# Dummy transposes on TensorE at the start of seven stages and inside the recurrence stage

## The edit

Dummy transposes (`keep_warm(nc, m, bank, n)`: n of them into a PSUM bank, with no wait) are added on TensorE: at the start of seven stages, 20 to 36 of them, in front of the first rows' transposes; 8 or 10 behind these; and at three places of the recurrence stage, the last of which has a wait for the channels' readers in front of it. Nothing else is changed.

```diff
@@ -1341,6 +1341,8 @@
                         mm.then_inc(chan_mm.sem, 1)
 
             def to_tokens(c):
+                if c == 0:
+                    keep_warm(nc, m, 2, 38)
                 pe.wait_ge(*scanned.upto(KD * (c + 1)))
                 if c:
                     pe.wait_ge(*normed.upto(c))
@@ -1358,6 +1360,11 @@
                     to_channels(c + 2)
                 if c + 1 < CH:
                     to_tokens(c + 1)
+                if c == 0:
+                    keep_warm(nc, m, 2, 30)
+                elif c == CH - 1:
+                    pe.wait_ge(*chan_ready.upto(4 * CH))
+                    keep_warm(nc, m, 0, 58)
                 turn_chunk(nc, m, pe, u[:, c % 2, :, :], c, quant_ready.upto(c + 1), turned, ints_ready)
                 rows_out(nc, m, pe, ints, wo, c, ints_ready, out_mm, out_ready)
 
@@ -1817,7 +1824,9 @@
                     mm = nc.tensor.matmul(m.ps[:, at:at + D], hints[:, i % 2, k, :], w_down[:, k, :], start=(k == 0), stop=(k == KH - 1))
                 mm.then_inc(out_mm.sem, 1)
 
+            keep_warm(nc, m, 7, 36)
             turn_rows(0)
+            keep_warm(nc, m, 7, 8)
             if gated:
                 up(0, 0)
             for i in range(T + LAG + 2):
@@ -2387,7 +2396,9 @@
                     if t % 2:
                         mm.then_inc(v_mm.sem, 1)
 
+            keep_warm(nc, m, 4, 22)
             turn(0)
+            keep_warm(nc, m, 4, 8)
             for c in range(CH):
                 qk_products(c)
             if not dense:
@@ -3207,7 +3218,10 @@
                     pairs = [((h_high, h_low)[l][:, c % 2, j, toks], w_down[i][:, j, :]) for j in range(KH) for i, l in ((0, 0), (0, 1), (1, 0))]
                     split_products(nc, m.ps[:, at:at + D], pairs).then_inc(out_mm.sem, 1)
 
+            keep_warm(nc, m, OUT_BANKS[0], 36)
             for c in range(CH + 2):
+                if c == 1:
+                    keep_warm(nc, m, OUT_BANKS[0], 10)
                 if 1 <= c <= CH:
                     up(c - 1)
                 if prepares and c == CH:
@@ -3443,7 +3457,9 @@
                     if t % 2:
                         mm.then_inc(v_mm.sem, 1)
 
+            keep_warm(nc, m, 4, 20)
             turn(0)
+            keep_warm(nc, m, 4, 8)
             for c in range(CH):
                 qk_products(c)
                 if c + 1 == CH:
@@ -3708,7 +3724,9 @@
                     if j == KH - 1:
                         mm.then_inc(out_mm.sem, 1)
 
+            keep_warm(nc, m, 4, 24)
             turn_chunk(nc, m, pe, first.rows[:, 0], 0, first.ready.upto(1), turned, low_ready, OT)
+            keep_warm(nc, m, 4, 8)
             pe.wait_ge(*low_ready.upto(KD))
             for j in range(KH):
                 up(j)
```

## What the kernel has to compute

```python
def reference(x, cond, ...):
    # layer 0
    mx = _layernorm(x) * (1 + sc_msa) + s_msa
    i = _bitlinear(mx, wi, ni); f = jax.nn.sigmoid(_bitlinear(mx, wf, nf))
    i = jax.nn.silu(i) * (1 - f)
    o = _hgrn_scan(i, f)
    g = _bitlinear(mx, wg, ng)
    o = _rmsnorm(o, gn, 1e-05) * jax.nn.silu(g)
    x = x + g_msa * _bitlinear(o, wo, no_)
    x = x + g_mlp * _hgrn_mlp(mlp_in, wm1, nm1, wm2, nm2)
    # layers 1, 2 and 3 (bitlinear in layer 2, rmsnorm in 2 and 3)
    h = layernorm(x, g1, be1) * (1.0 + scale_msa) + shift_msa
    x = x + gate_msa * attention(h, Wqkv, bqkv, Wproj, bproj)
    h = layernorm(x, g2, be2) * (1.0 + scale_mlp) + shift_mlp
    x = x + gate_mlp * (jax.nn.gelu(h @ W1 + b1, approximate=False) @ W2 + b2)
```

## Baseline

| | us |
|---|---|
| time, median of 3 runs | 938.75 (938.68 to 940.01) |
| the profiled execution's own time | 939.34 |
| its span (slowest core, core 0) | 937.8 |
| spans of the 8 cores | 926.7 to 937.8 |
| TensorE busy with matmuls | 678.8 (72%) |
| VectorE busy | 669.3 (71%) |

### One profiled run, no edit

One profiled execution on the slowest core, in us unless ns is written; L12 is line 12 of the kernel. 1 busy time (PEld: TensorE's weight loads), 2 busy tenths in 40 slices (PEclk: granted clock), 3 DMA queues, 4 the chain that ended last, 5 costly groups with the idle time before them and its releaser, 6 DMA issues. The chain is left out here.

```text
span 937.8 us, 16551 instructions; the slowest of 8 cores (926.7 to 937.8 us)
## 1 busy us (share of the span) xinstructions
PE 678.8 (72%) x5133; PEld 336.9 (36%) x5148; DVE 669.3 (71%) x1373; ACT 538.1 (57%) x674; POOL 256.4 (27%) x240
## 2 busy tenths in 40 slices
PE   1233573154668999999975896799999998465876
PEld 0112332122435333333333384533333334344464
DVE  3576757887975899999616468579999962787532
ACT  4867863136734378777871633337777786354422
POOL 1121326435642103000001744300350000354433
PEclk9997788557979699999996997869999999788997
DMA  8994000031025101000001202310100000211000
GB/s 249 337 312 168 6 1 1 0 95 51 1 74 132 39 2 36 2 2 2 2 2 42 104 2 105 115 35 1 36 2 2 2 2 2 85 62 40 1 1 12
DMA packets 18468, 50.77 MB, mean 54 GB/s; under 512 B 3904, under 2 KB 10957, under 8 KB 15950
## 3 DMA queue, kind: packets, MB, share of 16 engines
q1 hardware_dynamic: 18376, 49.70, 16.9%
q10 hardware_dynamic: 8, 0.00, 0.0%
HBM read 45.16 MB, written 4.47 MB: 53 GB/s over the span
## 5 line engine op out<-in xcount | busy, mean ns | idle before, releaser
L2842 ACT ACTIVATE arena<-ps 128x1024 f32<-128x1024 f32 x256 | 247.6, 1022 | 80.8 <-PE ps L2704 80.5
L2790 DVE TENSOR_REDUCE arena<-ps 128x1 f32<-128x512 f32 x448 | 276.1, 683 | 18.1 <-PE ps L2674 16.4
L2720 PE MATMUL ps<-arena 128*32 128x256 f32 x2048 | 161.3, 395 | 3.4 <-ACT arena L2842 1.4
L2674 PE MATMUL ps<-arena 48*128 48x512 bf16 x480 | 157.7, 403 | 2.7 <-DVE arena L2787 1.4
L2704 PE MATMUL ps<-arena 49*128 49x512 bf16 x512 | 116.8, 388 | 4.7 <-ACT arena L2842 4.2
L2674 PEld LDWEIGHTS ps<-arena 48*128 48x128 bf16 x480 | 41.4, 94 | 129.5 <-issue 126.4
L2004 POOL TENSOR_TENSOR arena<-arena,neghalf 128x4 f32<-128x4 f32 (+1 forms) x12 | 16.9, 1407 | 245.1 <-DVE arena L1967 110.9
L2138 PE MATMUL ps<-arena,w 128*128 128x512 bf16 (+1 forms) x236 | 60.6, 420 | 19.0 <-DVE arena L2130 17.0
L2720 PEld LDWEIGHTS ps<-arena 128*32 128x32 f32 x2048 | 43.7, 108 | 72.6 <-issue 67.2
L2636 POOL COPY arena<-arena 128x64 f32<-128x64 f32 x64 | 11.7, 237 | 169.1 <-PE ps L2720 168.9
L1399 PE MATMUL ps<-ident,arena 128*128 128x128 f32 x108 | 20.5, 350 | 48.6 <-DVE arena L1295 19.7
(11 more groups left out here) (396 smaller groups left out, 1233.1 us busy)
## 6 DMA issues: line engine op xcount, KB each, us to landing
arena<-in_ada_w SPq DMA_DIRECT2D x6, 1536.0 KB, 23.5
arena<-in_w SPq DMA_DIRECT2D x7, 1024.0 KB, 10.9
arena<-qk SPq DMA_DIRECT2D x72, 64.0 KB, 2.2
qk<-arena SPq DMA_DIRECT2D x16, 256.0 KB, 2.5
arena<-in_cond_w SPq DMA_DIRECT2D x1, 3584.0 KB, 14.2
arena<-in_w SPq DMA_DIRECT2D x3, 768.0 KB, 8.2
arena<-in_w SPq DMA_DIRECT2D x1, 2048.0 KB, 23.8
arena<-in_ada_w SPq DMA_DIRECT2D x1, 1792.0 KB, 10.5
```

What stands on the lines that cost most here:

```text
L2674: return nc.tensor.matmul(m.ps[:, bank:bank + BANK], q_st[rows, s, j // 2, q * P:(q + 1) * P], k_st[rows, s, j // 2, half * BANK:(half + 1 ...
L2720: mm = nc.tensor.matmul(m.ps[32 * j:32 * j + 32, PV_BANK + cols.start:PV_BANK + cols.stop], v_st[:, h // 2 % 2, t, j, :], prob[:, step % S ...
L2790: nc.vector.tensor_reduce(maxes[:, h % 2, col, half:half + 1], m.ps[:, bank:bank + BANK], AX.X, ALU.max).then_inc(maxed.sem, 1)
L2842: nc.scalar.activation(prob[:, step % SLOTS, 2 * r:2 * r + 2, :].rearrange("p j n -> p (j n)"), m.ps[:, (2 + 2 * r) * BANK:(4 + 2 * r) * B ...
```

## A guess before measuring

Every stage was taken as a block that no engine enters before all have left the last, so front dummies lie on the path. Terms: 38 - 3 - 11 - 2 = +22 us, giving 961 us, range 950 to 969.

## Timing with the edit

Slower: a run takes 2.2% more time than it did.

The changed kernel takes 956.86 us, median of 4 runs (956.24 to 962.56), against 938.71 us for the kernel before on the same chip (936.85 to 940.01): a ratio of 1.0215, with an interval of 1.0172 to 1.0258. It is slower by 18 us.

A forecast was written before the change was run, and what follows sets the result against it.

The forecast's parts named there:

- The main cause: At the seven stage starts: the idle time of 4.4 to 9.5 us is a block-edge wait; the new dummies stand behind it.
- What the dummies cost by themselves: In front of the first rows of the seven stages: dummies take together 38 us, all on the path.
- the clock rises after some 5 us of dummies: At the seven starts: estimate that the granted clock, 0.50 to 0.57 there, rises after some 5 us of dummies.
- What the clock gives back: In the seven stages: faster transposes return 3 us in all, faster first products 11 us in all.
- What other engines hide: In the seven stages: VectorE and GpSimd go on with the second chunk and absorb some 2 us.
- The recurrence stage: VectorE scans until 155.90 us, 38 dummies end before that, the others lie in real waits: nothing either way.
- The dummies behind the transposes: Between transposes and first products: 8 dummies, 0.9 us, fit into a wait of 2 to 3 us and are free.
- The way to the other side: At the seven starts: dummies lie in PE's own wait, only 3 + 11 us return, about 925 us; faster overall given 0.05.

## Looking back

### Why the prediction was right, and where its sum was not

**The main cause.** The 196 dummies in front of the first rows stand behind the edge between two stages, where the rows are already finished, so the rows wait for them. Added alone they made the kernel 957.47 us against 937.1, the same loss as the whole change (956.86 against 938.71). Moved to the other side of the same edge, and even made more (330), they left the kernel at 932.44 us, and doubled where they stand they made it 978.7. The wait that they were to fill is a barrier: at 581.88 us VectorE and TensorE enter a stage together, 0.35 us after GpSimd's last addition, and 2.9 us after the rows had been ready. TensorE's idle time ahead of the first of the seven starts is 8.23 us before and 8.09 after. The prediction had this from the trace of the kernel before, and its range of 950 to 969 us holds the measured 956.86, 4 us below its 961.

**What the dummies cost by themselves: right.** Forecast 38 us in front of the first rows, measured 39.7 on core 4 (36 of them in 6.96, 6.61 and 7.04 us; 22 in 4.93 and 4.35; 20 in 4.50; 24 in 5.32). The forecast rested on an estimate, given without a row, that the clock rises after some 5 us of dummies. The trace of the kernel before shows it: where TensorE takes up its work at 101.80, 204.60, 272.70 and 921.02 us, it has the full clock 5.1 to 5.5 us later, though after 3.4 us at 817.27 and after 6.6 at 124.60 (core 0: stretch, length, busy us (instructions) of PE, granted clock, DMA share, GB/s):

```profile
101.80:107.25 5.45, 5.45 (x24) 0.50 0.00 0
107.35:108.35 1.00, 0.16 (x3) 1.00 0.00 0
204.60:209.65 5.05, 5.04 (x12) 0.50 1.01 302
209.75:210.75 1.00, 0.80 (x4) 1.00 1.06 393
272.70:277.90 5.20, 5.20 (x14) 0.50 0.31 69
278.00:279.00 1.00, 1.00 (x10) 1.00 0.00 0
921.02:926.45 5.43, 5.43 (x26) 0.50 0.01 3
926.55:927.55 1.00, 1.00 (x11) 1.00 0.00 0
817.27:820.65 3.38, 3.19 (x7) 0.50 1.02 410
820.70:821.70 1.00, 0.00 (x0) 1.00 1.06 434
124.60:131.10 6.50, 6.43 (x26) 0.50 0.01 3
131.20:131.60 0.40, 0.00 (x0) 1.00 0.00 0
```

The same for the seven groups of the changed kernel, core 4, each from its first dummy:

```profile
200.47:206.25 5.78, 5.78 (x27) 0.50 0.49 88
206.35:207.35 1.00, 1.00 (x11) 1.00 1.13 373
273.16:277.95 4.79, 4.79 (x23) 0.50 0.72 242
278.00:279.00 1.00, 1.00 (x11) 1.00 0.16 26
512.51:516.85 4.34, 4.34 (x21) 0.50 0.64 117
516.95:517.95 1.00, 1.00 (x10) 0.81 0.80 250
581.88:585.15 3.27, 3.27 (x16) 0.50 0.61 147
585.25:586.25 1.00, 1.00 (x10) 0.81 0.79 306
828.37:834.30 5.93, 5.93 (x28) 0.50 0.73 156
834.40:835.40 1.00, 1.00 (x11) 1.00 1.08 434
876.25:882.10 5.85, 5.85 (x28) 0.50 0.64 154
882.20:883.20 1.00, 1.00 (x10) 1.00 0.04 12
938.42:943.55 5.13, 5.13 (x24) 0.50 0.00 0
943.65:944.65 1.00, 1.00 (x11) 1.00 0.00 0
```

The clock rose 5.8, 4.8, 4.4, 3.3, 6.0, 5.9 and 5.2 us after the first dummy, 5.1 in the mean (twice to 0.81 only). Over all 8 cores it was 2.7 to 6.0 us, 4.5 in the mean of the 51 groups (of 56) that began at 0.50, so the 5 us are no fixed delay. The lengths of the groups are within 0.7 us of the forecast. In each of the seven stretches up to the rise TensorE had nothing but f32 transposes. At 1.00, 8 transposes take 1.04 us and not 1.94, and the first products 0.24 and not 0.45 each.

**What the clock gives back: right in kind, too large.** The forecast was 3 us from transposes and 11 from first products. With the dummies where they cost nothing, the seven stages became 8.3 us shorter, not 14. About half of that comes with the 8 or 10 dummies behind the transposes: with these alone, six of the stages (all but layer 1's MLP, where some cores ran at a clock of 0.81) were 4.0 us shorter, and with the front groups moved 7.6. The forecast took every faster product for a gain. In the wide rows the pace of the second chunk is set by VectorE, whose list runs from the first chunk's low parts to the second chunk's rows. Kernel before, then changed kernel, timelines of all engines:

```profile
863.80 1.40 DVE L1961 BATCH_NORM_STATS2 arena<-X 128x6 f32<-128x256 f32 x4
864.41 4.54 PE L2138 MATMUL ps<-arena,w 128*128 128x512 bf16 x11 [3.04 <-DVE arena L2130]
...
871.41 1.04 PE L1399 MATMUL ps<-ident,arena 128*128 128x128 f32 x8
...
874.60 0.87 DVE L1994 SCALAR_TENSOR_TENSOR arena<-arena,film 128x256 f32<-128x256 f32 x2
874.94 2.40 PE L2138 MATMUL ps<-arena,w 128*128 128x512 bf16 x6 [2.49 <-DVE arena L2130]
```

```profile
884.88 1.40 DVE L1970 BATCH_NORM_STATS2 arena<-X 128x6 f32<-128x256 f32 x4
885.33 2.54 PE L2147 MATMUL ps<-arena,w 128*128 128x512 bf16 x11 [2.09 <-DVE arena L2139]
...
891.35 1.06 PE L1406 MATMUL ps<-ident,arena 128*128 128x128 f32 x8 [0.86 <-DVE arena L2003]
...
895.67 0.87 DVE L2003 SCALAR_TENSOR_TENSOR arena<-arena,film 128x256 f32<-128x256 f32 x2
896.01 2.72 PE L2147 MATMUL ps<-arena,w 128*128 128x512 bf16 x6 [3.60 <-DVE arena L2139]
```

The 11 products take 2.54 us in place of 4.54, and VectorE gets from its statistics to the last rows in 10.79 us in place of 10.80. The 2 us turn into a wait of TensorE: before the second chunk's transposes and products it stood idle for 2.49 us before and for 4.46 after (0.86 + 3.60). This stage pays 4.26 of its 4.50 us of dummies, and even with the dummies moved away it gains 0.06.

**What other engines hide: the step that failed.** The forecast let VectorE and GpSimd absorb 2 us in all, without a row for it. It was about 14: of 39.7 us of dummies, 17.5 stayed in the stages and 8.3 are the clock's (39.7 - 17.5 - 8.3 = 13.9, with the clock's part taken from the run with moved dummies). The largest part, 6.3, lies in layer 2's MLP, where 7.04 us of dummies cost 0.58 by the median of the cores (7.04 - 0.58, less 0.19 that the stage gained with moved dummies); three other stages hide 2.1 to 2.3 each. TensorE's timeline of its start, before (core 0) and after (core 4):

```profile
813.20 1.94 PE L1781 MATMUL ps<-ident,arena 128*128 128x128 f32 x8 [9.45 <-PEq L2928]
817.27 3.19 PE L1807 MATMUL ps<-w,arena 128*128 128x512 bf16 x7 [2.13 <-ACT arena L1840]
821.77 1.02 PE L1807 MATMUL ps<-w,arena 128*128 128x512 bf16 x4 [1.31 <-DVE arena L1631]
827.17 1.94 PE L1781 MATMUL ps<-ident,arena 128*128 128x128 f32 x8 [4.38 <-DVE arena L1612]
```

```profile
828.37 7.04 PE L157 MATMUL ps<-ident 128*128 128x128 f32 x36 [9.30 <-PEq L2939]
...
838.66 1.67 PE L1814 MATMUL ps<-w,arena 128*128 128x512 bf16 x7 [1.51 <-ACT arena L1849]
841.00 1.02 PE L1814 MATMUL ps<-w,arena 128*128 128x512 bf16 x4 [0.67 <-DVE arena L1638]
844.18 1.56 PE L1788 MATMUL ps<-ident,arena 128*128 128x128 f32 x8 [2.15 <-DVE arena L1619]
```

The first products start 6.2 us later within the stage (10.29 after its start, not 4.07), but the second rows' transposes only 1.8 later (15.81, not 13.97): TensorE had waited there for 4.38 us for VectorE, which prepares these rows meanwhile. On these two cores the stage is 1.7 us longer for its 7.04 us of dummies. That wait stood in the trace of before and was not used. With twice the dummies the slack is gone and this stage grows by 4.7 us more. The two errors, 6 us too much given back and 12 too little hidden, pull opposite ways. With a cost 2 us higher the seven stages come to +17.5, and that the forecast sum of +22 lies only 4 us above the measured +18 is in part luck.

**Outside the seven stages the forecast had nothing, and something is there.** In the profiled execution of the changed kernel the attention stages are 2.0 and 4.2 us longer. Their length goes with the granted clock: in the kernel before, layer 2's attention took 186.8 us on the cores that had 1.00 in it and 193.2 to 193.6 on those with 0.94 and 0.95; in the changed kernel six cores had 0.95 or 0.96 and needed 190.7 to 193.4. More dummies did not lengthen them further: with the front groups doubled the two stages took 190.37 and 190.17 us. What lowers the clock there was not settled.

**The recurrence stage: nearly nothing, as forecast, with one term overlooked.** The forecast had the first 38 dummies end ahead of VectorE's scan. They do, but the 8 transposes behind them don't leave enough of the slack; on core 2 (timeline of VectorE):

```profile
145.70 9.29 DVE L1247 TENSOR_TENSOR_SCAN arena<-arena 128x512 f32<-128x512 f32 x4 [4.35 <-ACT arena L1379]
155.56 1.42 DVE L1262 BATCH_NORM_STATS2 arena<-ps 128x6 f32<-128x256 f32 x4 [0.57 <-PE ps L1352]
```

VectorE, which had no wait there before, waits 0.57 us for the tokens, and the stage is 57.53 us in place of 57.07.

**The dummies behind the transposes: free where they stand, as forecast.** They take 1.04 us at full clock and a wait of 1.5 us is still left after them. With the front groups alone, so without these, the loss is the same. By themselves they made five of the seven stages 0.2 to 1.5 us shorter and the wide rows 0.3 longer. Yet the kernel with them alone took 943.93 us against 937.1 (ratio 1.0061, 1.0026 to 1.0097). In its profiled execution the slow cores are those whose granted clock stood at 0.81 in layer 1's MLP; whether these dummies cause that is open, so it is not shown that the kernel as a whole gets them for nothing.

**The way to the other side**, that the idle time is TensorE's own wait for rows, is excluded by the run with doubled dummies. By that reading the first half would have filled the wait and most of the second still fitted, at full clock; 196 more cost 21.8 us, and the idle time in front of them stayed at 8.09 us.

### What to carry to other kernels

Before filling an engine's idle time at the start of a stage, look at who else starts at the same moment: when all engines resume together (here TensorE and VectorE both at 581.88 us), the wait is a barrier, and filler written at the head of the new stage runs behind it and delays finished work (here the seven stages by 17.5 us); it belongs at the tail of the stage before, sized to the idle time there. A delay put on one engine costs less than its length wherever that engine waits for another a few microseconds on (here 7.04 us cost 0.58 ahead of a wait of 4.38), so read the next wait before adding lengths. A faster first burst is worth only what the next wait in the stage does not take back: here 8 us of the 14 forecast.

### What the runs showed of the hardware that was not expected

The traces show a third value of the granted clock beside 0.50 and 1.00. In layer 1's MLP, between 535 and 555 us, it was 0.81 on cores 0, 1, 6 and 7 and 1.00 on cores 2 to 5 in one execution (the groups behind the transposes alone), 0.81 on cores 4 to 7 and 1.00 on cores 0 to 3 in another (without the front groups), and in the profiled execution of the changed kernel 0.76 on cores 4 and 5, with 0.91 to 1.00 on the six others (0.76 is a mean with stretches of 0.50 in it; from 597.5 to 617.5 us core 4 stood at 0.81). There that MLP took 69.4 us on core 4 and 61.8 to 64.1 on the six others.

In the first of the three executions the lower clock took two pairs of cores while the other pair of each die stood at 1.00, in the second the four cores of one die, in the third one pair, beside cores 6 and 7 of the same die at 0.91 and 1.00. Since all eight cores run this MLP nearly together in every kernel, what decides which execution is hit stays open.
